# Separate rings for the first and second expert matrices

### What is the reference?

```python
# B, T, C = 2, 1024, 128; hidden width I = 512; E = 8 experts; K = 2
logits = relu(xf @ Wr1 + br1) @ Wr2 + br2
gates = softmax(logits)
tg, ti = top_k(gates, K)
tg = softmax(tg / K)
out = silu(xf @ Ws1 + bs1) @ Ws2 + bs2                 # shared expert
for e in range(E):
    h = silu(xf @ We1[e] + be1[e]) @ We2[e] + be2[e]   # We1[e]: 128x512, We2[e]: 512x128
    out = out + sum(tg * (ti == e), -1)[:, None] * h
```

### What was edited?

The single load task is split in two. `w1_ld` fetches the first matrix once the first-matrix matmuls of three blocks before are done (`m_hid`), `w2_ld` fetches the second once the second-matrix matmuls of three blocks before are done (`m_out`). Each has three semaphores of its own, and each set of matmuls waits for its own matrix. The buffers lie where they lay, in the same space, and the bytes moved are the same. SyncE reads the expert's number from memory twice per block where it read it once. The scheduler is given 1.0 and 0.5 us for the two tasks where it had 1.5 for one, and orders all engines' work anew.

```diff
--- before.py
+++ after.py
@@ -232,7 +232,8 @@
             "x_in0 x_in1 x_in2 col_in tr_in tr2_in mod_in lru_in small_in out_in")
         (m_in, ws_in, z_in, xs1_in) = sems("m_in ws_in z_in xs1_in")
         xd_in = sems(" ".join(f"xd_in{g}" for g in range(NG)))
-        w_in = sems("w_in0 w_in1 w_in2")
+        w1_in = sems("w1_in0 w1_in1 w1_in2")
+        w2_in = sems("w2_in0 w2_in1 w2_in2")
         xb_in = sems("xb_in0 xb_in1 xb_in2")
         y_in = sems("y_in0 y_in1 y_in2")
         xb1_in = sems("xb1_in0 xb1_in1 xb1_in2")
@@ -370,9 +371,9 @@
                           "upper:3.0 small:1.5 mod0_rows:1.2 mod_rows:2.0 mod_xc:0.5"),
             "POOL": stages("a_rs:1.1 a_ws:1.4 b_rs:1.1 b_mod:2.6 x_ga:1.26 g0:2.5 g1:2.5 e_sc:2.5 d_rs:1.1 d_ht:2.6 d_rs2:1.1 "
                            "d_rs3:1.1 e_rs:1.1 e_mod:2.6 e_rs2:1.1 e_rs3:1.1 f_x:2.6"),
-            "SP": stages("xd_st:0.5 w_ld:1.5 y_st:0.5 x_ld:0.5 y_st1:0.5"),
+            "SP": stages("xd_st:0.5 w1_ld:1.0 w2_ld:0.5 y_st:0.5 x_ld:0.5 y_st1:0.5"),
         }
-        BY_DMA = "xd_st w_ld x_ga g0 g1 e_sc y_st x_ld y_st1".split()
+        BY_DMA = "xd_st w1_ld w2_ld x_ga g0 g1 e_sc y_st x_ld y_st1".split()
         A_ORDER = ("a_ve a_rs a_xn a_tp a_h a_bu a_u a_ws a_y a_yc a_hid0 a_gel0 a_hid1 a_gel1 a_z a_t a_bk a_x "
                    "b_ve b_rs b_xn b_tp b_h b_r1 b_rl b_lg b_top b_cn b_rk b_oh b_tab b_tac").split()
         B_ORDER = ("c_w c_x "
@@ -446,13 +447,14 @@
             task("blk_rest", g, ("blk", g), ("mod_xc", 0), ("b_rk", 2 * g + 1))
             for n in blocks_of(g):
                 i, o = m_entry(n), m_outs(n)
-                task("w_ld", n, ("blk", g), ("m_out", n - 3) if n >= 3 else None)
+                task("w1_ld", n, ("blk", g), ("m_hid", n - 3) if n >= 3 else None)
+                task("w2_ld", n, ("blk", g), ("m_out", n - 3) if n >= 3 else None)
                 task("x_ga", n, ("blk_ix", g), ("m_tp", n - 3) if n >= 3 else None, ("xd_st", 2 * g), ("xd_st", 2 * g + 1))
                 task("m_tp", n, ("x_ga", n), ("m_xt", n - 1) if n else None)
                 task("m_xt", n, ("m_tp", n), ("m_hid", n - 2) if n >= 2 else None)
-                task("m_hid", n, ("m_xt", n), ("w_ld", n), entry[i - 2], hid_entry[i - 1])
+                task("m_hid", n, ("m_xt", n), ("w1_ld", n), entry[i - 2], hid_entry[i - 1])
                 task("m_act", n, ("m_hid", n), ("blk_rest", g), entry[i - 1], ("m_out", n - 2) if n >= 2 else None)
-                task("m_out", n, ("m_act", n), out_entry[o - 1])
+                task("m_out", n, ("m_act", n), ("w2_ld", n), out_entry[o - 1])
                 task("m_y", n, ("m_out", n), ("y_st", n - 3) if n >= 3 else None)
                 task("y_st", n, ("m_y", n))
         for n in range(NG * NB - 1):
@@ -644,7 +646,7 @@
                 sp.wait_ge(b_mod, c + 1)
                 load(XD0[c // 2][(c % 2) * CH:(c % 2 + 1) * CH, :].rearrange("(t p) d -> p t d", p=P), HT[:, tsl(c), :], xd_in[c // 2])
 
-            def w_ld(n):
+            def w1_ld(n):
 
                 g, b = divmod(n, NB)
                 if n == 0:
@@ -652,11 +654,20 @@
                 if b == 0:
                     sp.wait_ge(blk_w, g + 1)
                 if n >= 3:
+                    sp.wait_ge(m_hid, m_entry(n - 3) + 1)
+                e = sp.value_load(EBI[0:1, g, b:b + 1], min_val=0, max_val=NE - 1)
+                load(WSLOT[n % 3][:, 0:HID], A["L0_ffn_We1"][bass.ds(e, 1), :, :].rearrange("a p n -> p (a n)"), w1_in[n % 3])
+
+            def w2_ld(n):
+
+                g, b = divmod(n, NB)
+                if b == 0:
+                    sp.wait_ge(blk_w, g + 1)
+                if n >= 3:
                     sp.wait_ge(m_out, m_outs(n - 3) + 1)
                 e = sp.value_load(EBI[0:1, g, b:b + 1], min_val=0, max_val=NE - 1)
-                load(WSLOT[n % 3][:, 0:HID], A["L0_ffn_We1"][bass.ds(e, 1), :, :].rearrange("a p n -> p (a n)"), w_in[n % 3])
                 load(WSLOT[n % 3][:, HID:].rearrange("p (j n) -> p j n", j=NJ0),
-                     A["L0_ffn_We2"][bass.ds(e, 1), :, :].rearrange("a (j p) n -> p (a j) n", p=P), w_in[n % 3])
+                     A["L0_ffn_We2"][bass.ds(e, 1), :, :].rearrange("a (j p) n -> p (a j) n", p=P), w2_in[n % 3])
 
             def y_st(n):
 
@@ -677,7 +688,7 @@
                 sp.wait_ge(m_y, outs(2 * e + 2))
                 load(YS1[e * CAP:(e + 1) * CAP, :].rearrange("(p i) d -> p (i d)", p=P), Y1[e % 3], y_in[e % 3])
 
-            run("SP", xd_st=xd_st, w_ld=w_ld, y_st=y_st, x_ld=x_ld, y_st1=y_st1)
+            run("SP", xd_st=xd_st, w1_ld=w1_ld, w2_ld=w2_ld, y_st=y_st, x_ld=x_ld, y_st1=y_st1)
             for c in range(NC):
                 sp.wait_ge(f_o, c + 1)
                 sp.dma_start(out_rows[:, tsl(c), :], X[:, tsl(c), :]).then_inc(out_in, 16)
@@ -1232,7 +1243,7 @@
 
                 i = m_entry(n)
                 pe.wait_ge(m_xt, n + 1)
-                pe.wait_ge(w_in[n % 3], 32 * (n // 3 + 1))
+                pe.wait_ge(w1_in[n % 3], 16 * (n // 3 + 1))
                 pe.wait_ge(m_act, i - 1)
                 for j in range(NJ0):
                     last = mm(i % 2, WSLOT[n % 3][:, j * P:(j + 1) * P], XT0[n % 2], cols=slice(j * BLK, (j + 1) * BLK))
@@ -1242,6 +1253,7 @@
 
                 pe.wait_ge(m_act, m_entry(n) + 1)
                 pe.wait_ge(m_y, m_outs(n))
+                pe.wait_ge(w2_in[n % 3], 16 * (n // 3 + 1))
                 for j in range(NJ0):
                     last = mm(3, A0[n % 2][:, j, :], WSLOT[n % 3][:, HID + j * D:HID + (j + 1) * D],
                               start=(j == 0), stop=(j == NJ0 - 1), cols=slice(0, D))
```

### What did one profiled run look like?

How to read it: one execution, slowest core, us unless ns; L and a number is a source line. 1 busy time by engine, 2 the same in 40 slices (tenths; PEclk the granted TensorE clock), 3 DMA queues, 4 the chain that set the end, 5 groups by cost and what they waited for, 6 DMA issues and landing times.

```text
span 561.1 us, 6675 instructions
## 1 busy us (share of the span) xinstructions
PE 365.1 (65%) x1950; PEld 280.2 (50%) x1950; DVE 263.7 (47%) x1063; ACT 183.5 (33%) x473; POOL 227.6 (41%) x230
## 2 busy tenths in 40 slices
PE   3479999898898879947688844425455607992000
PEld 3234658665567876747666734313244605882000
DVE  6994662850166840235535448684656510121122
ACT  1033251138844432434555421114221004550010
POOL 3022400063263221785525268877332670003773
PEclk9999885899999988998889995555865557997555
DMA  5590000315557564165656511101000014411222
GB/s 128 135 335 3 20 19 1 89 45 157 148 160 198 148 173 145 48 194 148 156 143 154 163 39 38 37 11 38 1 0 0 22 54 121 138 71 67 72 72 62
DMA packets 59656, 52.64 MB, mean 94 GB/s; under 512 B 9111, under 2 KB 47876, under 8 KB 59620
## 3 DMA queue, kind: packets, MB, share of 16 engines
q1 hardware_dynamic: 55076, 42.89, 26.0%
q0 software_dynamic: 4544, 9.32, 6.6%
HBM read 39.67 MB, written 12.52 MB: 93 GB/s over the span
## 4 chain that ended last, share of the span: by engine, by line
PE 49%; DVE 18%; POOL 11%; issue 9%; DMA 6%; ACT 4%; SPq 1%; POOLq 0%; ACTq 0%; DVEq 0%
PE PS L1038 44%; POOL YG L767 6%; PE PS L1043 4%; DMA RE<-in_L_ffn_We_dram 3%; POOL slots L771 3%; DVE ST L1391 2%; ACT RE L929 1%; DVE XN L1410 1%; SPq L589 1%; PE PS L1257 1%; DVE YG L1754 1%; DVE YG L1752 1%; DVE MV L1394 1%; DMA outs<-RF 1%; POOL RS L714 1%
## 5 line engine op out<-in xcount | busy, mean ns | idle before, releaser
L767 POOL DMA_INDIRECT RF<-tokens,XIX x46 | 46.8, 1018 | 131.1 <-PE PS L1229 69.4
L767 POOL DMA_INDIRECT YG<-outs,YIX x64 | 62.3, 973 | 74.0 <-DMA outs<-RF 55.8
L929 ACT ACTIVATE RE<-PS,B1B 128x128 f32<-128x128 f32 x184 | 52.6, 369 | 71.8 <-PE PS L1038 71.7
L1038 PE MATMUL PS<-RF,RE 128*128 128x128 f32 x368 | 54.0, 293 | 31.6 <-issue 21.1
L714 POOL TENSOR_TENSOR RS<-VE,MH 128x4 f32<-128x4 f32 x32 | 33.7, 1053 | 83.5 <-DVE VE L1402 73.1
L1038 PEld LDWEIGHTS PS<-RF,RE 128*128 128x128 f32 x368 | 47.9, 202 | 39.4 <-issue 33.2
L1038 PE MATMUL PS<-RE 128*128 128x128 f32 x368 | 52.3, 288 | 1.9 <-DVE RF L1738 1.9
L1038 PEld LDWEIGHTS PS<-RE 128*128 128x128 f32 x368 | 48.9, 204 | 9.2 <-issue 6.8
L1738 DVE COPY RF<-PS 128x128 f32<-128x128 f32 x46 | 13.3, 290 | 73.7 <-PE PS L1038 73.7
L771 POOL DMA_INDIRECT slots<-HB,SLI x32 | 32.0, 1001 | 10.7 <-issue 8.7
L1745 DVE COPY RF<-PS 128x384 f32<-128x384 f32 (+1 forms) x16 | 7.9, 491 | 49.8 <-PE PS L1038 49.8
(11 more groups left out here) (279 smaller groups left out, 753.5 us busy)
## 6 DMA issues: line engine op xcount, KB each, us to landing
RE<-in_L_ffn_We_dram SPq DMA_DIRECT2D x92, 256.0 KB, 3.2
outs<-RF SPq DMA_DIRECT2D x46, 64.0 KB, 3.3
slots<-RE SPq DMA_DIRECT2D x4, 640.0 KB, 6.5
RF<-slots SPq DMA_DIRECT2D x8, 320.0 KB, 3.0
outs<-RF SPq DMA_DIRECT2D x8, 320.0 KB, 2.2
X<-in_L_attn_x3d_dram SPq DMA_DIRECT2D x4, 256.0 KB, 3.2
M<-in_L_ffn_moe_w_dram SPq DMA_DIRECT2D x1, 1024.0 KB, 8.8
tokens<-HT SPq DMA_DIRECT2D x4, 256.0 KB, 3.0
```

The source lines that it names most:

```text
L767: nc.gpsimd.indirect_dma_start(out=dst, out_offset=None, in_=src, in_offset=bass.IndirectOffsetOnAxis(ap=index, axis=0)).then_inc(sem, 16)
L929: last = nc.scalar.activation(A0[n % 2][:, j, :], PS[:, i % 2, j * BLK:(j + 1) * BLK], ACT.Silu, bias=B1B[:, g, b, j:j + 1])
L1038: return nc.tensor.matmul(PS[0:rows, bank, cols], lhsT, rhs, start=start, stop=stop)
```

### How long did it take before?

| | |
|---|---|
| time, median of 3 runs (lowest to highest) | 560.42 us (559.86 to 566.55) |
| the profiled execution's own time, its span | 562.87 us, 561.1 us |
| mean granted TensorE clock | 0.807 |
| TensorE matmul busy | 365.1 us (65%) |
| VectorE, GpSimd, ScalarE busy | 263.7, 227.6, 183.5 us |
| share of the last-ending chain: TensorE, VectorE, GpSimd, DMA | 49%, 18%, 11%, 6% |
| expert-matrix loads | 92 of 256 KB, median 3.2 us from issue to landing |

### What was predicted before the run?

TensorE was taken to bound the kernel, busy 166.8 of 210 us from 130 to 340 us. Most of 26.2 us of waits plus perhaps 2 us, less what is given back, made 17 us net: 560.4 - 17 = 543 us, range 530 to 558.

### What happened to the run time?

The edit saved 3.6% of the run time.

| | before | after |
|---|---|---|
| median of the runs (lowest to highest) | 560.14 us (557.8 to 566.55) | 539.1 us (534.85 to 547.11) |
| ratio to before | | 0.9635, 95% interval 0.9542 to 0.9728 |
| the profiled execution's own time, its span | 562.87 us, 561.1 us | 534.85 us, 533.1 us |
| TensorE matmul busy | 365.1 us | 350.0 us |

The change saves 21 us by the medians.

A forecast was written before the change was run, and what follows sets the result against it.

The forecast's parts named there:

- 21.1 us of 'issue' are in truth the weight transfer: TensorE between 120 and 324 us: 14 waits put down to "issue", 21.1 us, were read as waits for the expert matrices.
- The change removes most of these 26.2 us: Ahead of expert matmuls, most of 21.1 + 5.1 = 26.2 us of waits would go, all on TensorE's path.
- The gain comes from issuing the first matrix's load over 4 us sooner: With rings of their own, first-matrix loads are issued over 4 us sooner, removing the example's 2.79 us idle.
- its own example: First-matrix matmuls at 261.01, after 2.79 us idle, about 4.0 us behind the issue of their pair of loads at 256.98.
- Fewer waits save perhaps 2 us of half-speed matmuls: Some expert matmuls ran at half speed after a long wait; fewer waits would save perhaps 2 us of that.
- Given back: the next waits, and the new order: Next waits (activation, copy of turned tokens, second matrix) take some back; reordering all work moves several us either way.
- It could end slower, with first-matrix loads stuck in the one queue: Loads behind second-matrix waits or stores gain nothing, reordered fillers cost TensorE some 6 us: 566 us; slower by over 2%, 0.06.
- The net: Whole kernel: 17 us saved after what is given back, from 560.4 to 543 us.

### Why was the prediction nearly right, and where it was not?

- **The main cause.** The expert matmuls waited for weights much longer than they had to. In the kernel before, 23 waits, 31.1 us in all, ended 0.09 us after the *second* matrix of a block had landed, ahead of matmuls that read only the first. The gain has two parts of about equal size. With the order of work on the compute engines held as it was, letting the first-matrix matmuls wait for the first matrix alone took 546.5 us against 559.0 us (12.5 us less; ratio 0.983, interval 0.971 to 0.995). Fetching the first matrix as soon as its own matmuls were done, with one wait for both matrices, took 545.0 us against 557.6 us (12.6 us less; ratio 0.974, 0.965 to 0.983). Both together took 534.1 us against 559.0 us (24.9 us less; ratio 0.961, 0.949 to 0.973). The reordering that the change brings along adds nothing that could be measured: with it the kernel takes 539.1 us, ratio 0.964 (0.954 to 0.973).

- **"21.1 us of 'issue' are in truth the weight transfer": right.** The prediction added them to the 5.1 us that the profile names as weights. Every one of these 19 waits (26.2 us) ended 0.09 us after a landing of weights, and separate waits and an early release, with the old order, left 7.3 us. Four waits more, 4.9 us, were of the same kind under a third name, ScalarE's copy of the turned tokens. The prediction left these out.

- **"The change removes most of these 26.2 us": right.** After it, 3.2 us are left.

- **"The gain comes from issuing the first matrix's load over 4 us sooner": only half of it.** The load did go out that much sooner: in the changed kernel 1.6 us after the matmuls that free its buffer, before 6.6 us (medians of 43 blocks). But the prediction had no term for the first matmuls no longer waiting for the second transfer of the pair, though the diff shows it. In its own example the matmuls began at 261.01 after 2.79 us of idle time. Their matrix had landed at 259.81 and the other one at 260.93, so 1.12 us of the 2.79 needed no earlier load. This part was worth 12.5 us by itself. The sum came out because the prediction took the waits as a whole and did not add them up by mechanism.

- **"Fewer waits save perhaps 2 us of half-speed matmuls": mis-sized.** TensorE's busy time in the stage fell from 167.4 to 159.5 us, by 8.0 us. With both parts and the old order it fell by 9.5 us, with as many matmuls (1089 against 1090), and the granted clock of the stage rose from 0.96 to 1.00. The half speed is the lower of the clock's two levels, 1.2 GHz against 2.4 GHz: in the trace of before eight expert matmuls took 2.05 us after 3.25 us of idle time, with a granted clock of 0.50 just behind their start, and 1.13 us at 1.00 after 2.79 us of idle time. The Trainium skill, TensorE: Matmul & The Clock Gate, Part 1, says that the array's clock drops to the lower level after idling and that there are no levels between. The traces agree on the two levels. They do not bear out that every stall taken out takes slow matmuls with it: separate waits alone took out 11.6 us of idle time and no busy time (168.0 us, granted clock 0.94), the early release alone 6.9 and 3.1 us, both together 17.5 and 9.5 us. The saving came in full only where nearly all long stalls were gone.

- **"Given back: the next waits, and the new order": right in kind, and it can be named.** Inside the stage a single wait of 5.8 us for gathered tokens appeared. Since its last gather for a block (at 224.01) GpSimd had done four gathers of expert results, one small operation (1.03 us) and two multiplications for the second layer. The multiplications, the gather that came late and the wait, in the timeline of after:

```profile
231.25 1.28 POOL L761 TENSOR_TENSOR HT<-XN,MODR 128x512 f32<-128x512 f32 x1
...
232.62 1.25 POOL L763 TENSOR_TENSOR HT<-HT,MODR 128x512 f32<-128x512 f32 x1
...
234.03 0.99 POOL L778 DMA_INDIRECT RF<-tokens,XIX  x1 [0.15 <-issue]
...
237.52 0.47 PE L1240 MATMUL PS<-ID,RF 128*128 128x128 f32 x1 [5.79 <-DMA RF<-tokens,XIX]
```

  Behind the stage, up to the end, the profiled execution of the changed kernel took 242.1 us where the one before took 237.1 us. This comes with the new order and not with the split loads: two other kernels with the new order took 243.2 and 244.1 us there, and four with split loads and the old order 233.4 to 235.3 us. So the reordering paid back some 5 to 9 us behind the stage.

- **"It could end slower, with first-matrix loads stuck in the one queue": it did not, but the danger is real.** With the changed order of all engines and the first matrix released late as before, the kernel took 602.6 us. With each pair of loads kept together in the queue besides, it took 584.9 us, so a load that waits ahead of loads that could go costs some 17 us. The Trainium skill, DMA: Bandwidth & Descriptors, section Anatomy of one DMA (it is written there for GpSimd's DMAs), says that a DMA engine does not wait on semaphores, and that the wait is held on the issuing sequencer. The trace agrees for SyncE's loads: in the slower of these two kernels a second-matrix load went out 7.2 us (median) after its buffer was free, behind a first-matrix load that still waited, and in the other 1.9 us.

- **The net.** 17 us were forecast, 21 us were measured. The prediction set some 11 us of its 26.2 + 2 us off against the next waits and the new order, without a term for each, so that the sum came this near is partly luck. The profiles have 22.0 us less idle time and 8.0 us less busy time in the stage, 3.0 us ahead of it, and 5.0 us given back behind it.

### What carries over to other kernels?

Where one semaphore covers two transfers that are used one after the other, give each its own, and release each buffer by its own last reader: here the two were worth about the same, 12.5 and 12.6 us by the medians. Set a wait in front of matmuls, whatever name it has in the profile, beside the landings of the transfers that they need, and ask whether they read the one that came last. When the order of work comes from a scheduler, a change of a dependency is two changes. Run the new dependency with the old order first: here the old order would have been at least as good, and an order made for early weights costs 4.6% to 8.4% when the weights come late.

### What did the runs show of the hardware that was not expected?

In TensorE's stage the idle time saved by the two parts adds up (11.6 + 6.9 us alone, 17.5 us together) and the busy time does not (none and 3.1 us alone, 9.5 us together, granted clock 0.94, 0.97 and 1.00). The whole times add up within their intervals, which are some 5 to 7 us wide to either side: 12.5 + 12.6 us against 24.9 us by the medians, 1.7% + 2.6% against 3.9% by the ratios.

The second read of the expert's number, which each block now needs, takes the issuing queue 0.27 us and another 0.15 us of register work. With both loads of a pair released together, the second then goes out about 1.1 us after the first, where it was 0.43 us, and lands 1.6 us after it instead of 0.9 us (medians). That did no harm in this kernel, since no second-matrix matmuls waited for it there.

The start of the expert stage moves by several microseconds between profiled executions of kernels that share the same order (118.1 us with separate waits alone, 125.3 us with both parts). The granted clock between 110 and 120 us was 0.81 in the first and 0.50 in the second, but the first expert load went out 7.2 us later already (97.6 and 104.8 us), and why stays open. This is why the stages were compared by their lengths, and the whole kernels by their medians.
